# Sharing the value copies between VectorE and ScalarE, and reordering work around them, in a Perceiver block

**Profiler page.** The page is one execution under the profiler, slowest core; times in us unless marked ns, Lnnn a source line. Parts: engine busy times, 40 slices in busy tenths (PEclk is TensorE's granted clock), DMA queues, the critical chain, the costliest instruction groups (busy, mean ns, idle before and its releaser), DMA issues.

```text
span 236.3 us, 5254 instructions
## 1 busy us (share of the span) xinstructions
PE 227.4 (96%) x2032; PEld 198.2 (84%) x2032; DVE 125.8 (53%) x334; ACT 121.4 (51%) x278; POOL 56.9 (24%) x94
## 2 busy tenths in 40 slices
PE   7899899999999999998999999999999999999993
PEld 6799687879888888876874497999999999999992
DVE  3778845444543535456146634222557765868573
ACT  1448752435536151623343233575753878878770
POOL 1668470707154252510040001514000000000000
PEclk9999999999999999999999999999999999999998
DMA  5996000000000000094243332360056588988401
GB/s 127 339 311 217 6 0 3 0 3 0 3 0 3 1 3 3 11 276 165 96 148 77 137 89 91 116 241 0 3 161 196 185 268 263 342 286 276 164 0 47
DMA packets 20863, 27.51 MB, mean 116 GB/s; under 512 B 5464, under 2 KB 16480, under 8 KB 20832
## 3 DMA queue, kind: packets, MB, share of 16 engines
q1 hardware_dynamic: 20480, 26.88, 35.8%
q10 hardware_dynamic: 352, 0.22, 0.3%
HBM read 26.84 MB, written 0.26 MB: 115 GB/s over the span
## 4 chain that ended last, share of the span: by engine, by line
PE 83%; DVE 6%; DMA 3%; POOL 3%; ACT 1%; issue 1%; SPq 1%; DVEq 0%
PE bank L744 12%; PE bank L1124 11%; PE bank L735 8%; PE bank L1200 6%; PE bank L796 5%; PE bank L774 4%; PE bank L762 4%; PE bank L967 3%; PE bank L1065 3%; PE bank L695 3%; PE bank L1092 3%; PE bank L1099 3%; PE bank L1072 3%; PE bank L1206 3%; DMA keys<-in_ctx 2%; PE bank L1054 2%
## 5 line engine op out<-in xcount | busy, mean ns | idle before, releaser
L583 POOL TENSOR_SCALAR p_sb<-p_sb,rrec 128x320 f32<-128x320 f32 x28 | 29.9, 1085 | 44.3 <-DVE rrec L1674 44.3
L1335 ACT ACTIVATE p_sb<-s_sb,nmax_s 128x320 f32<-128x320 f32 x32 | 17.6, 552 | 17.8 <-DVE nmax_s L1661 17.8
L1124 PE MATMUL bank<-xg,eW 128*128 128x128 f32 x224 | 26.2, 275 | 0.0
L1124 PEld LDWEIGHTS bank<-xg,eW 128*128 128x128 f32 x224 | 25.6, 192 | 0.3 <-issue 0.3
L1354 ACT ACTIVATE pT<-bank 128x384 f32<-128x384 f32 x18 | 8.5, 492 | 26.1 <-PE bank L774 26.1
L1661 DVE CUSTOM_DVE_ANT_0 s_sb<-bank,neg_mask 128x320 f32<-128x320 f32 x32 | 13.8, 487 | 14.1 <-PE bank L762 14.1
L1516 ACT ACTIVATE hT<-bank,vec_cols 128x128 f32<-128x128 f32 x56 | 18.0, 364 | 3.2 <-PE bank L1124 1.6
L1960 DVE TENSOR_TENSOR eW_low<-eW,eW_high 128x2048 fp32r<-128x2048 f32 x7 | 16.0, 2292 | 4.5 <-ACT eW_high L1522 4.5
L1689 DVE COPY v_ctx<-bank 128x512 f32<-128x512 f32 x16 | 11.0, 691 | 13.7 <-PE bank L744 13.7
L735 PE MATMUL bank<-xT_high,Wk_high 128*128 128x256 f32 x80 | 17.4, 299 | 0.6 <-ACT kT L1322 0.6
L735 PE MATMUL bank<-xT_low,Wk_high 128*128 128x256 f32 x80 | 16.1, 283 | 0.0
(11 more groups left out here) (244 smaller groups left out, 490.6 us busy)
## 6 DMA issues: line engine op xcount, KB each, us to landing
eW<-in_L_ffn_W SPq DMA_DIRECT2D x16, 1024.0 KB, 5.3
aW<-in_L_attn_W SPq DMA_DIRECT2D x2, 1024.0 KB, 6.0
Wq<-in_L_xattn_Wq SPq DMA_DIRECT2D x2, 512.0 KB, 7.3
Wk<-in_L_xattn_Wkv SPq DMA_DIRECT2D x2, 512.0 KB, 8.4
keys<-in_ctx SPq DMA_DIRECT2D x4, 256.0 KB, 4.1
Wv<-in_L_xattn_Wkv SPq DMA_DIRECT2D x1, 1024.0 KB, 7.7
Wout<-in_L_xattn_Wout SPq DMA_DIRECT2D x1, 1024.0 KB, 8.7
aWV<-in_L_attn_W_V SPq DMA_DIRECT2D x2, 512.0 KB, 5.3
```

What stands on the lines that cost most here:

```text
L583: pool.tensor_scalar(here, here, rrec[:, n:n + 1], None, ALU.mult).then_inc(p_scaled, 1)
L1124: last = pe.matmul(bank[f % 4][:, 0:tokens], eW1[k][:, d, f * P:(f + 1) * P], tokens_in[:, d, :], start=(d == 0), stop=(d == DT - 1))
L1335: act.activation(p_sb[:, q % 2, b % 2, j, data_cols(b)], s_sb[:, n, :], ACT.Exp, bias=nmax_s[:, n:n + 1], scale=-1.0, accum_out=rsum[:, n: ...
```

**Old kernel.**

| what | us | share |
|---|---|---|
| median of three runs | 238.13 | |
| the profiled execution | 238.13 | |
| its span | 236.3 | 100% |
| TensorE busy | 227.4 | 96% |
| VectorE busy | 125.8 | 53% |
| ScalarE busy | 121.4 | 51% |
| GpSimd busy | 56.9 | 24% |
| value copies on VectorE, v_ctx (16 of 691 ns) | 11.0 | |
| first value projection starts at | 32.16 | |
| last round ends, output projection starts at | 109.74 | |

**Computes.**

```python
x = x + xattn(ctx_1024, layernorm(x), mask, ...)     # x: (4, 64, 256), ctx: (4, 1024, 256)
x = x + attn(layernorm(x), W_Q, W_K, W_V, W_O, ...)  # cosine attention by cumulative sums, then the MLP (W1, W2)
x = x + ffn(x, w_gate, W1, b1, W2, b2)               # 8 experts, top 2

def xattn(x, latents, mask, g1, b1, g2, b2, Wq, Wkv, Wout):   # 16 heads of 64
    xn, ln_lat = layer_norm(x, g1, b1), layer_norm(latents, g2, b2)
    q = ln_lat @ Wq
    k, v = split(concatenate([xn, ln_lat], axis=1) @ Wkv)
    weight = einsum("bhld,bhnd->bhln", q * scale, k * scale)  # + mask, softmax over n
    out = einsum("bhln,bhnd->bhld", softmax(weight), v)
    return out @ Wout
```

**Patch.**

- ScalarE copies the last value chunk of each round (one in each of the eight), instead of VectorE, which keeps the others. ScalarE does this after its key copies of the round and ahead of its turned copies.
- The first output sum goes into bank 6 instead of bank 4, and starts when three batches' attended sums have been copied; it no longer waits for value copies.
- The second half of W_V is rounded on ScalarE after all six early key copies instead of after the third batch's affine, and its low part is made on VectorE in round 0, behind the sums' inverses, instead of ahead of the first round.
- The MLP's first weights are loaded after the first transpose of the next layer norm's result instead of after the last projection, the second ones after the second such transpose instead of after the output projection.

```diff
-    OUT_BANK = (4, 0)
+    OUT_BANK = (6, 0)
...
+            sp.wait_ge(zt_done, 1)
             sp.dma_start(aW1[:], t["L0_attn_W1"].rearrange("(t p) n -> p t n", p=P)).then_inc(ld_aw1, 16)
-            sp.wait_ge(wout_done, TT)
+            sp.wait_ge(zt_done, TT)
             sp.dma_start(aW2[:], t["L0_attn_W2"].rearrange("(t p) n -> p t n", p=P)).then_inc(ld_aw2, 16)
...
                 pe.wait_ge(ld_wout, 16)
-                pe.wait_ge(attn_ready, 2)
-                pe.wait_ge(v_evac, nth("v", len(PROJ) - 1))
+                pe.wait_ge(attn_ready, B - 1)
                 output_projection(0, range(HP // 2))
...
                 for b in range(B):
                     read_keys(b)
                     affine(b)
-                    if b >= 1 and b < 3:
-                        high_values_weight(b - 1)
+                    if b == 1:
+                        high_values_weight(0)
                 for n in range(QUADS, AHEAD):
                     read_keys(n)
+                high_values_weight(1)
                 n = AHEAD
+                def read_last_values(n):
+
+                    kind, of, (tile, half) = PROJ[n]
+                    act.wait_ge(v_evac, nth("v", n))
+                    wait(act, pv_done, (of - 1) * QUADS)
+                    act.wait_ge(proj_done, n + 1)
+                    act.activation(v_ctx[:, of % 2, tile, half * INNER // 2:(half + 1) * INNER // 2], bank[4 + n % 2][:],
+                                   ACT.Copy).then_inc(v_evac, 1)
...
+                    if m >= 2 and m % 2 == 0:
+                        read_attended(m // 2 - 1)
+                    read_last_values(n - 1)
                     if m == SMALL_ROUND:
                         read_small()
-                    if m >= 2 and m % 2 == 0:
-                        read_attended(m // 2 - 1)
...
                 split_values_weight(0)
                 split_keys(2)
-                split_values_weight(1)
                 split_keys(3)
...
-                    for fill in FILL[m]:
+                    if m == 0:
+                        split_values_weight(1)
+                    for fill in FILL[m][:-1]:
                         if fill[0] == "v":
                             read_values(n)
                         n += 1
+                    n += 1
```

**Effect.** New time over old: 0.9889, so faster.

The changed kernel takes 235.37 us (median of four runs, 235.18 to 235.82) against 238.03 us of the kernel before in the same comparison. The ratio is 0.9889 with a 95% interval of 0.9869 to 0.991, so it is 1.1% faster, 2.66 us by the medians. The profiled execution took 235.82 us with a span of 234.0 us; TensorE is busy for 227.2 us of it (97%), at a granted clock of 0.997. VectorE's busy time falls from 125.8 to 121.3 us and ScalarE's rises from 121.4 to 125.9 us. The gain comes almost all out of TensorE's idle time (8.9 us before, 6.8 us after); its busy time is nearly the same.

The account below looks back on a forecast made before the run. The prediction took TensorE to bound the kernel where the change acts. It summed 0.85 us (front) and 0.95 us (tail) to 1.8 us off 238.13 us, so 236.3 us, range 235.5 to 237.4 us.

Parts of the forecast that it names:

- the front: Before the first value projection: moving W_V's rounding and subtraction later removes 0.85 us of TensorE's 0.92 us of waits.
- the tail: At the first output sum: using free bank 6 removes about 0.95 us of the 1.03 us wait for VectorE's copy.
- the rounds: Steady rounds: ScalarE's value copy replaces VectorE's where TensorE had no wait, so nothing was expected.
- the loads: MLP weight loads: they come later but are needed only some 25 us after their new start, so no cost.
- The way to the other side: Seven rounds: ScalarE's copy delays its turned copies 0.35 us each, TensorE waits 2.45 us, making 238.8 us; slower: chance 0.03.

**Why the prediction was right in its direction and its places, and too small.**

**The main cause.** TensorE bounded the kernel where the change acts, and the change removes its waits in two places outside the steady rounds: in the front two waits for key copies (brackets of 0.65 and 0.27 us), in the tail one for a value copy ahead of the first output sum (1.03 us). With these two parts alone, and neither ScalarE's value copies nor the later loads, the kernel took 235.43 us, against 237.82 us of the kernel before and 235.37 us of the whole change. The traces put 1.14 us on the front (W_V's rounding and subtraction later; the mean of three traces against that of four) and 1.26 us on the tail (the first output sum in bank 6), 2.40 us of the 2.66 us by the medians. The ratio's interval, 0.9869 to 0.991, leaves a gain of 2.1 to 3.1 us, so the rest need not have a cause.

**The places and the direction** held: faster by over 0.2%, from the front and from the tail. Nothing was forecast from the rounds and nothing from the loads; with ScalarE's copies alone the kernel took 238.13 against 237.82 us, with the later loads alone 237.89 against 237.93 us.

**The step that failed is the size of the two terms**: 0.85 us for the front, where the traces show 1.14, and 0.95 us for the tail, where they show 1.26. Both were taken from the brackets of the waits, 0.92 and 1.03 us, less a little. That made 1.8 us and 236.3 us, and a range that ended at 235.5 us, just above the measured 235.37. With the two terms as the traces show them the sum is 2.40 us and the time 235.73 us, inside the range; the 0.36 us from there to the measured time are the kernel before's own time, 238.03 us in this comparison and not 238.13, and 0.26 us to which no part was traced.

Why the tail's term was too small: I took the bracket of 1.03 us for the whole loss. In the kernel before, the last rows ahead of that wait are these (timeline, TensorE):

```profile
107.64 0.62 PE L744 MATMUL bank<-Wv_high,xT_low 128*128 128x512 f32 x2
...
108.09 0.61 PE L744 MATMUL bank<-Wv_low,xT_high 128*128 128x512 f32 x2
```

Two products take 0.61 us from start to end, but in an unbroken stream the next two start after 0.45 or 0.46 us. The bracket counts from the end of the last two (108.70), while the output product could have started at about 108.55 (108.09 + 0.46); in the changed kernel it did follow the last value rows by 0.46 us (106.82 to 107.28). So the stop costs 1.19 us (109.74 less 108.55), and the first rows behind a stop are slow as well: the eight products of the output sum are followed by the transposes after 1.80 us in the kernel before and 1.72 us with no stop. Together that is 1.27 us, and the chains show 1.26. The Trainium skill, "TensorE: Matmul & The Clock Gate", section "Step-by-step: what each phase is for", says that one matmul's drain (its last column's way through the array) overlaps the next one's fill, so that a lone one costs more than one in a stream; these rows agree, with 0.61 us for a pair against 0.46 us between pairs.

Why the front's term was too small: the same applies to its waits of 0.65 and 0.27 us. Ahead of the first, pairs of products lasted 0.40 us and started 0.24 us apart, so the next could have started at 24.87 us (24.63 + 0.24) and started at 25.67: 0.80 us, and the chunk's second pair came after 0.34 us instead of 0.24. Ahead of the second, the value projection could have started at 31.73 us (31.49 + 0.24) and started at 32.16: 0.43 us. The two stops cost 1.23 us in this trace, for brackets of 0.92 us together, and the changed kernel's one trace came to the last round 1.28 us earlier than this one. The other error there had little weight. I expected the rounding, now ahead of the exponentials, to take back 0.07 us; with the two works on W_V moved alone, a weight load still waited 0.20 us for the key copy, and in the whole change none did.

How the front's two waits share the gain was read too firmly out of one trace. They stand one behind the other, and when the first was short the second grew: with the old front and only the loads moved, the second early chunk started 0.64 us earlier than in the kernel before, but the value projection only 0.31 us. The first wait goes with ScalarE's own wait for VectorE some 2 us ahead of it; in the kernel before this is

```profile
23.11 1.02 ACT L1306 ACTIVATE xt<-bank,gb_cols 128x256 f32<-128x256 f32 x2 [0.60 <-DVE xT_low L1631]
```

With the rounding in its old place this bracket was 0.60, 0.53 and 0.29 us and absent in two traces, and the second early chunk started at 25.67, 25.57, 25.22, and 25.03 and 24.87 us. With the rounding moved it was 0.67 and 0.65 us in two traces, and TensorE had no bracket at the chunk (24.78 and 24.67 us): without the rounding ScalarE has the time to spare. With the subtraction alone moved the last round came at 103.56 us, against 104.38 in the mean with the old front and 103.24 with both works moved. So VectorE's subtraction, which I treated as the smaller part, gives 0.82 us in that one trace, and ScalarE's rounding the other 0.32 us. That split is not settled: the old front alone moves by 0.29 us from trace to trace, and the rounding was not moved by itself.

**The way to the other side** was that ScalarE's value copy would hold back its turned copies, for which TensorE would wait in each of seven rounds. TensorE waited in round 0 alone, 0.18 us. There the copy starts 0.57 us behind the first transpose of the probabilities, in round 2 0.26 us behind it. Why the first one is late is open; with ScalarE's copies alone it was late in the same way, and with W_V and bank 6 alone the wait was not there.

**What stays open** is 0.22 us by which the whole change's trace is shorter between the turning of the last probabilities (109.16 us) and the last store; it lies at the first transpose of the layer norm's result. The kernel before, the one with only the work on W_V moved and the one with W_V and bank 6 spend 0.40 to 0.44 us on that piece of the chain; the whole change, bank 6 alone and the later loads alone 0.22 us; with the gap ahead of it the copies alone spend 0.77 us and the subtraction alone 0.89 us. No single part goes with it. Up to the issue of the last store the whole change's trace is 2.76 us ahead of the kernel before's (230.78 against 233.54 us), but its span is only 2.3 us shorter, as the time from that issue to the span's end was 3.2 us and not 2.8. In the other six traces it lay between 2.8 and 3.2 us, so two single spans do not price a part to better than some 0.4 us.

**What to carry to other kernels.**

Where TensorE bounds a kernel, look for its few stops outside the steady state, and count a stop from when the next product could have started (the start of the last rows plus the spacing in the stream), not from the end of the last row; here this made 1.03 us of bracket 1.26 us of time. The wait for a bank was here a wait for an engine's place in its list of work: another bank removed it at once, and another engine for the last copy did nothing, as the bank waited for was that of the copy before it. Before dividing a front's gain among waits that stand one behind the other, look at more than one trace, since the second grows when the first shrinks.

**What the runs showed of the hardware.**

A stop of TensorE cost more than the idle time that its bracket shows: a bracket of 0.65 us was 0.80 us of lost start time, one of 0.27 us 0.43, and one of 1.03 us 1.19. With pairs of 256-column products at a granted clock of 0.995, the first two after a stop were 0.34 us apart, against 0.24 us in the stream.

The front's start moves from run to run: with the same instructions of TensorE up to there, the second early chunk began at 25.67, 25.57, 25.03 and 24.87 us in four kernels with the old front. The last round's place then differed by 0.29 us. A difference of this size between two traces says nothing without more traces.

The tail repeats far better than the front: the stretch from the last round's scores to the turning of its probabilities took 7.17 us in the five kernels with the output sum in bank 4 and 5.91 or 5.92 us in the three with bank 6.
